# Second attention of a two-layer block: probabilities times values as fp32 products on one fp32 copy of each strip

## The diff under test

The values are kept as one fp32 tensor, without a low part and without GpSimd's copies of a tile. The transposed probabilities of a strip are copied once, to fp32: VectorE copies strips 1 and 3, ScalarE strips 0 and 2 (by the parity of s). The product of each head is one fp32 product. The idle product now stands in the middle of every group, in all four strips, and the loop over tiles on TensorE is written out in full.

```diff
@@ first attention @@
-                pe.wait_ge(a_vl, k.t + 1)
+                pe.wait_ge(a_vc, k.t + 1)
...
-                act.copy(v1h[:, k.t, :, 0:DH],
+                act.copy(v1[:, k.t, :, 0:DH],
...
-            def a_v_low(k):
-                dve.wait_ge(a_vc, k.t + 1)
-                tt(v1l[:, k.t, :, 0:DH], bank(4 + k.p)[:, D:2 * D].rearrange("p (h e) -> p h e", e=DH),
-                   v1h[:, k.t, :, 0:DH], ALU.subtract).then_inc(a_vl, 1)
...
-                                  (AHEAD, a_early_moments), (2, a_v_low), (0, a_stats), (2, a_mask),
+                                  (AHEAD, a_early_moments), (0, a_stats), (2, a_mask),
@@ second attention, GpSimd @@
-                nc.gpsimd.tensor_copy(vch[:, k.p, :, :], v1h[:, k.t, :, :])
-                nc.gpsimd.tensor_copy(vcl[:, k.p, :, :], v1l[:, k.t, :, :]).then_inc(c_vv, 1)
...
@@ second attention, TensorE @@
             def c_values(s):
                 def step(k):
-                    if s > 0:
-                        idle_products(1, bank(k.p)[:, NH * (DH + 1):BLK], gate_row[:, 0:BLK - NH * (DH + 1)])
-                    pe.wait_ge(c_tl, k.t * 4 + (s + 1))
+                    pe.wait_ge((c_tc, c_tl)[s % 2], k.t * 2 + s // 2 + 1)
                     if s == 0:
 
-                        pe.wait_ge(c_ql, min(T, k.t + 2) if isinstance(k.t, int) else k.t + 2)
-                        pe.wait_ge(c_vv, k.t + 1)
+                        pe.wait_ge(c_ql, min(T, k.t + 2))
                     for c in range(DC):
                         for par in range(2):
                             h = c * NBD + 2 * s + par
                             at = (2 * c + par) * P
-                            terms = ((pTh, vch), (pTh, vcl), (pTl, vch))
-                            for m, (a, v) in enumerate(terms):
-                                last = mm(bank(k.p)[:, h * (DH + 1):(h + 1) * (DH + 1)],
-                                          a[:, s % 2, at:at + P], v[:, k.p, h, :],
-                                          start=(m == 0), stop=(m == len(terms) - 1))
+                            last = mm(bank(k.p)[:, h * (DH + 1):(h + 1) * (DH + 1)],
+                                      pT[:, s % 2, at:at + P], v1[:, k.t, h, :], start=True, stop=True)
+                        if c == 0:
+                            idle_products(1, bank(k.p)[:, NH * (DH + 1):BLK], gate_row[:, 0:BLK - NH * (DH + 1)])
                     last.then_inc(c_v, 1)
...
-            steps(pe, T, stages)
+            steps(pe, T, stages, peel=T)
@@ second attention, ScalarE @@
-                    act.copy(pTh[:, s % 2, :], bank(2 + s % 2)).then_inc(c_tc, 1)
+                    act.copy(pT[:, s % 2, :], bank(2 + s % 2)).then_inc(c_tc, 1)
...
-                stages.append(((s + 1) // 4, c_ptcopy((s + 1) % 4)))
+                if s % 2 == 1:
+                    stages.append(((s + 1) // 4, c_ptcopy((s + 1) % 4)))
@@ second attention, VectorE @@
-            def c_low(s):
+            def c_turned(s):
                 def step(k):
-                    dve.wait_ge(c_tc, k.t * 4 + (s + 1))
-                    tt(pTl[:, s % 2, :], bank(2 + s % 2), pTh[:, s % 2, :], ALU.subtract).then_inc(c_tl, 1)
+                    dve.wait_ge(c_t, k.t * 4 + (s + 1))
+                    nc.vector.tensor_copy(pT[:, s % 2, :], bank(2 + s % 2)).then_inc(c_tl, 1)
...
-                stages.append((1, c_low(s)))
+                if s % 2 == 1:
+                    stages.append((1, c_turned(s)))
```

More of the change, by code:

```diff
@@ L155, in block_program @@
         gwT = sb("gwT", [P, DC, E])
-        v1h = sb("v1h", [P, T, NH, DH + 1], f16)
-        v1l = sb("v1l", [P, T, NH, DH + 1], f16)
+        v1 = sb("v1", [P, T, NH, DH + 1])
         rs = sb("rs", [P, 8, T])
@@ L220, in block_program @@
         khl = [take([2, DC, P], f16) for _ in range(2)]
-        vch, vcl = take([2, NH, DH + 1], f16), take([2, NH, DH + 1], f16)
         pr1 = take([2, 4 * P])
-        pTh, pTl = take([2, 4 * P], f16), take([2, 4 * P], f16)
+        pT = take([2, 4 * P])
         o1 = take([2, NH, DH])
@@ L293, in block_program @@
         ln_root = sem("ln_root")
-        a_xn, a_tr, a_trc, a_qk, a_qkc, a_v, a_vc, a_vl = [
-            sem(n) for n in ("a_xn", "a_tr", "a_trc", "a_qk", "a_qkc", "a_v", "a_vc", "a_vl")]
+        a_xn, a_tr, a_trc, a_qk, a_qkc, a_v, a_vc = [
+            sem(n) for n in ("a_xn", "a_tr", "a_trc", "a_qk", "a_qkc", "a_v", "a_vc")]
         folded, folded_c = sem("folded"), sem("folded_c")
@@ L317, in block_program @@
         st_done = sem("st_done")
-        c_xn, c_tr, c_trc, c_q, c_qc, c_ql, c_kh, c_kl, c_k, c_vv = [
-            sem(n) for n in ("c_xn", "c_tr", "c_trc", "c_q", "c_qc", "c_ql", "c_kh", "c_kl", "c_k", "c_vv")]
+        c_xn, c_tr, c_trc, c_q, c_qc, c_ql, c_kh, c_kl, c_k = [
+            sem(n) for n in ("c_xn", "c_tr", "c_trc", "c_q", "c_qc", "c_ql", "c_kh", "c_kl", "c_k")]
         c_s, c_sm, c_e, c_t, c_tc, c_tl, c_v, c_fin = [
@@ L458, in _ @@
             nc.gpsimd.memset(causal[:, :], 0.0).then_inc(pool_step, 1)
-            nc.gpsimd.memset(v1h[:, :, :, DH:DH + 1], 1.0)
-            nc.gpsimd.memset(v1l[:, :, :, DH:DH + 1], 0.0)
+            nc.gpsimd.memset(v1[:, :, :, DH:DH + 1], 1.0)
             nc.gpsimd.memset(ones[:, :], 1.0).then_inc(pool_step, 1)
@@ L648, in c_power @@
                                         ALU.pow).then_inc(norm_r, 1)
-            steps(pool, T, [(2, values), (0, add), (4, c_power), (3, later_keys)], peel=T)
+            steps(pool, T, [(0, add), (4, c_power), (3, later_keys)], peel=T)
             pool.wait_ge(d_am, 1)
```

## The computation

```python
x = x + _L0_xattn_ref(_layernorm(x), ctx_1024, ctx_1024, L0_xattn_w_q, L0_xattn_w_k, L0_xattn_w_v, 1)
x = x + _L0_ffn_ref(_layernorm(x), L0_ffn_w12, L0_ffn_w3, L0_ffn_gate_w)
x = x + _L1_xattn_ref(ctx_1024, _layernorm(x), ctx_1024, L1_xattn_Wk, L1_xattn_Wq, L1_xattn_Wv)
x = x + _L1_ffn_ref(_layernorm(x), ...)

# _L1_xattn_ref, after the projections kh, qh, vh (N_HEADS = 16, D_HEAD = 16)
scores = jnp.einsum('bqhd,bkhd->bhqk', qh, kh) / np.sqrt(D_HEAD)
attn = jax.nn.softmax(scores, axis=-1)
out = jnp.einsum('bhqk,bkhd->bqhd', attn, vh)
```

## Where the time went without the edit

| what | value |
|---|---|
| time, median of 3 runs | 538.19 us (535.84 to 538.54) |
| the profiled execution | 541.07 us, its span 539.4 us |
| busy over the span | PE 444.8, PEld 361.5, DVE 432.8, ACT 307.8, POOL 296.7 us |
| first attention, 40 to 60 us | PE 17.15, DVE 17.60, ACT 14.01 us busy of 20, granted clock 1.00 |
| end of the first attention, 100 to 120 us | granted clock 0.50 |
| second attention, 345 to 452 us | PE 93.73, DVE 99.69, ACT 98.16, POOL 78.51 us busy of 107, granted clock 0.98 |

### Its profile

The page is one execution under the profiler, slowest core; times in us unless marked ns, Lnnn a source line. Parts: engine busy times, 40 slices in busy tenths (PEclk is TensorE's granted clock), DMA queues, the critical chain, the costliest instruction groups (busy, mean ns, idle before and its releaser), DMA issues.

```text
span 539.4 us, 14064 instructions
## 1 busy us (share of the span) xinstructions
PE 444.8 (82%) x5022; PEld 361.5 (67%) x5022; DVE 432.8 (80%) x992; ACT 307.8 (57%) x770; POOL 296.7 (55%) x478
## 2 busy tenths in 40 slices
PE   3978887956899999999999846988888892777684
PEld 2867776852799999999999733776767662322242
DVE  1779886457699889998899634899999987999893
ACT  2656666416234554345536334899999996365660
POOL 6355578521476766766665359488888841000054
PEclk9899998556899999999999975899999996899988
DMA  7565662222121132211322197200000000000012
GB/s 259 205 201 186 202 202 81 88 51 59 43 63 60 59 104 77 67 60 59 113 68 59 50 192 120 43 21 19 20 19 20 10 2 1 0 0 0 2 58 98
DMA packets 31158, 41.04 MB, mean 76 GB/s; under 512 B 5552, under 2 KB 26320, under 8 KB 31120
## 3 DMA queue, kind: packets, MB, share of 16 engines
q1 hardware_dynamic: 23168, 26.83, 15.5%
q0 software_dynamic: 6912, 13.41, 10.1%
q10 hardware_dynamic: 1040, 0.35, 0.3%
HBM read 31.26 MB, written 9.32 MB: 75 GB/s over the span
## 4 chain that ended last, share of the span: by engine, by line
PE 38%; DVE 22%; ACT 14%; issue 11%; DMA 8%; POOL 3%; DVEq 1%; ACTq 1%; SPq 1%; POOLq 0%
PE ps L792 17%; PE ps L803 7%; ACT region_w L1129 6%; DMA region_r<-in_ctxT 3%; ACT region_w L1138 3%; DVE nm L1517 2%; DVE region_w L1621 2%; DVE region_w L1303 2%; PE ps L676 2%; DMA clips<-in_clip_down 2%; DVE region_w L1643 1%; PE ps L707 1%; PE ps L745 1%; PE ps L736 1%; DVE region_w L1524 1%
## 5 line engine op out<-in xcount | busy, mean ns | idle before, releaser
L792 PE MATMUL ps<-region_r,region_x 128*128 128x128 f16 x1872 | 112.5, 221 | 3.3 <-DVE region_x L1431 1.7
L792 PEld LDWEIGHTS ps<-region_r,region_x 128*128 128x128 f16 x1872 | 109.1, 99 | 5.2 <-issue 2.4
L1129 ACT ACTIVATE region_w<-ps,nm 128x128 f32<-128x128 f32 x256 | 77.3, 435 | 6.9 <-DVE nm L1517 6.9
L558 POOL DMA_INDIRECT planes<-region_r,dest_i x39 | 48.7, 1250 | 42.1 <-DVE region_r L1424 42.1
L1067 ACT ACTIVATE region_r<-ps 128x512 f32<-128x512 f32 x39 | 23.3, 598 | 76.1 <-PE ps L792 76.1
L803 PE MATMUL ps<-region_r 128*128 128x256 f16 x468 | 57.5, 273 | 1.9 <-DVE region_r L1418 1.9
L551 POOL DMA_INDIRECT xg_row<-rows_kept,source_i x39 | 39.6, 1014 | 33.6 <-DVE source_i L1390 17.5
L1524 DVE TENSOR_TENSOR region_w<-ps,region_w 128x512 f16<-128x512 f32 x64 | 43.9, 686 | 7.6 <-ACT region_w L1138 5.1
L803 PEld LDWEIGHTS ps<-region_r 128*128 128x128 f16 x468 | 44.1, 98 | 6.6 <-DVE region_r L1437 2.1
L1517 DVE TENSOR_REDUCE nm<-ps 128x4 f32<-128x512 f32 x64 | 43.5, 681 | 4.7 <-PE ps L874 4.7
L1138 ACT CAST region_w<-ps 128x512 f16<-128x512 f32 x64 | 42.6, 665 | 3.4 <-PE ps L884 3.3
(11 more groups left out here) (254 smaller groups left out, 1058.7 us busy)
## 6 DMA issues: line engine op xcount, KB each, us to landing
region_x<-in_experts SPq DMA_DIRECT2D x10, 768.0 KB, 4.5
stage<-in_experts SPq DMA_DIRECT2D x6, 768.0 KB, 4.4
xs<-in_x SPq DMA_DIRECT2D x4, 512.0 KB, 9.0
region_r<-in_ctxT SPq DMA_DIRECT2D x16, 128.0 KB, 4.3
rows_kept<-region_x SPq DMA_DIRECT2D x16, 128.0 KB, 2.2
region_w<-in_ctxT SPq DMA_DIRECT2D x16, 128.0 KB, 2.1
out_x<-region_r SPq DMA_DIRECT2D x16, 128.0 KB, 1.7
xs<-planes POOLq DMA_DIRECT2D x2, 768.0 KB, 11.3
```

What stands on the lines that cost most here:

```text
L558: pool.indirect_dma_start(out=planes[:, :], in_=y_out[:, n % 2, :], in_offset=None, out_offset=bass.IndirectOffsetOnAxis(ap=dest_i[:, n:n ...
L792: last = mm(bank(1 + 2 * k.p + n // HC)[:, n % HC * P:(n % HC + 1) * P], w[:, c, n * P:(n + 1) * P], xgT[:, k.p, (a + c) * P:(a + c + 1) * P],
L1129: last = act.activation(pr1[:, s % 2, j * P:(j + 1) * P], bank(4 + s)[:, j * P:(j + 1) * P], ACT.Exp, bias=nm1[:, s, j:j + 1])
```

## Measured

Slower: a run takes 19.3% more time than it did.

The changed kernel takes 640.73 us (639.94 to 642.75, 4 runs) against 538.37 us; the ratio is 1.1926, 95% interval 1.1886 to 1.1966. The change makes the kernel slower by 19%; 546.5 us was forecast. The profiled execution has a span of 638.2 us.

What follows compares the result with a forecast made beforehand. TensorE was to bound the second attention at 8.0 us a tile: 538.2 us plus 12, less 3.7 (3 from the first attention, 0.7 from a shorter tail), gives 546.5 us, range 539 to 553.

Steps and rivals of the forecast that it cites:

- The step that failed: Second attention, TensorE: eight fp32 loads plus the idle product take about 1.0 us a group, adding 2.1 us a tile.
- The direction, slower: Whole kernel: slower than 538.2 us, given a chance of 0.75, against 0.11 for same and 0.14 for faster.
- TensorE becomes the bound: Second attention: TensorE's occupancy rises from 5.9 to 8.0 us a tile and bounds it, +12 us over 15 tiles.
- The relief: Second attention: halved strip copies take about 1.5 us a tile off VectorE and 1.3 off ScalarE.
- The cost of fp32 at full clock: Second attention, TensorE: each fp32 product is two passes with a weight load each, at a pitch of 0.11 us.
- The first attention: First attention: loses VectorE's subtraction, 0.43 us a tile, on the chain to the next context load; 3 us given back.
- The strongest alternative: Second attention: fp32 loads hide behind neighbouring products, TensorE fits about 6.9 us a tile, kernel near 531 us; faster 0.14.
- the upper end of the range: Whole kernel: the slowest time in the forecast range, 553 us.

## Looking back

### Why the prediction was wrong

**The main cause: TensorE stayed at half clock through the whole stage.** The prediction took every duration of the second attention at the full clock that the kernel before has there, added the longer fp32 products to TensorE, and came to 8.0 us a tile and 546.5 us. The changed kernel took 640.73 us, because TensorE's granted clock was 0.50 (1.2 GHz) from the start of the stage at 320 us to its end at 550 us, and a tile took 14.2 us instead of 7.2. With one burst of 40 products that nothing reads in the first group of the stage, the clock rose to 1.00 (2.4 GHz), stayed there for the other tiles, and the kernel took 548.56 us, ratio to the kernel before 1.0166 (1.0125 to 1.0207). The stage then took 135.1 us, about 6 of them for the burst, against 230.7. So, as an estimate from these runs, about 230.7 - (135.1 - 6) = 102 us of the 105 that the stage lost are the clock, and some 4 us are what the change costs at full clock.

**The step that failed.** The prediction added load time to TensorE and left the clock as it was; it did not ask whether the new stream would still bring the clock up. The direction, slower, was forecast, but the reason given for it makes up about 4 us of the 105. Both kernels enter the stage at 0.50. Before the change, with twelve fp16 products to a group, the clock rose at about 342 us, 17 us behind the first product. After it, TensorE has no gap in its records from 330 to 550 us and the clock never rose. The Trainium skill, on its page "TensorE: Matmul & The Clock Gate" (Part 1: The HAM clock gate), says that the half rate is the default and that recent activity of TensorE releases it. The rise before the change fits that; after it, 220 us of records without a gap stayed at 0.50, so being recorded as busy was not enough here. The same stream held 1.00 for 115 us once the clock had been raised, so it ran on at either level, and the level from which it started decided.

**Which part of the change did it.** With three fp16 products for each fp32 one (the low parts left out), and the single copies, the middle idle product and the written-out loop all kept, the clock rose within the first tiles and the kernel took 519.04 us, ratio 0.9659 (0.9584 to 0.9734). So the other parts of the change do not lose the clock by themselves; it takes the fp32 products. With the fp32 products and their loads kept but 68 columns in each instead of 17, the clock rose by 340 us and the kernel took 546.08 us, 1.0142 (1.0085 to 1.02). So the fp32 loads alone do not lose it either; it takes the few columns in the products behind them. More idle products did not stand in for them: with three in each group instead of one, the clock stayed at 0.50 and the kernel took 667.43 us, 1.2404 (1.2339 to 1.247). Why three idle products to a group fail where wider products succeed stays open; no run measured what the chip counts.

**TensorE becomes the bound: right.** VectorE and ScalarE were forecast to stop bounding the stage. At full clock behind a burst, a tile had TensorE busy for all of its 7.62 us, VectorE for 6.15 and ScalarE for 6.11. The relief was smaller than forecast, though: the prediction took 1.5 us a tile off VectorE and 1.3 off ScalarE, and they fell by 0.8 (from 6.94) and 0.6 (from 6.73). On VectorE two operations of 0.69 us did go, but the scaling in the normalisation of each tile took 0.69 us on average behind a burst instead of 0.41; why is open.

**The cost of fp32 at full clock: too high.** The prediction took 0.11 us for each pass of an fp32 product, from runs of fp32 loads in the first attention, and 8.0 us a tile, 12 us for the stage. At full clock behind a burst, four passes took 0.37 us from their start to the start of what follows, 0.09 us each, and the tile 7.62 us; the stage, less the burst, was about 4 us longer than before. At half clock four passes took 0.72 us, 0.18 each. The same page of the Trainium skill (Weight-path perf modes) says that the fast weight load needs a type other than fp32. The trace agrees in direction: before the change, twelve fp16 loads with their products took 0.30 to 0.47 us from their start to the start of what follows, 0.03 to 0.04 each.

**The first attention: right in mechanism, and its size fits.** VectorE's subtraction was on the chain to the next context load, with 0.43 us a tile, and dropping it was put at 3 us. The last context load starts at 76.02 us instead of 79.77, and at 76.0 to 77.2 in the four other executions with the same first attention: 2.6 to 3.75 us earlier. The second attention starts at 319.54 us instead of 325.37, and at 318.75 to 322.13 in those others; what lies beyond the 3 us was not separated, and before the change there is one profile to compare with.

**The other side.** The strongest alternative that the prediction named was a faster kernel, with fp32 loads hidden behind their neighbours. It did not occur: at full clock the tile was 7.62 us with TensorE busy throughout. A loss beyond the upper end of the range was not among its cases. At the full clock it assumed, its sum of 546.5 us is near the 548.56 measured with the burst. That nearness is partly chance: the burst itself is about 6 us of that, and makes up for most of the 8 us by which the sum had the stage too long.

### What to carry to other kernels

A stage can keep or lose TensorE's full clock by the form of its products, with the same number of loads: here with 68 columns to a product or with 17. When a change swaps products with short loads for products with long loads and few columns, price the stage at half clock as well, and ask whether the stream can raise the clock from the level at which it enters. A TensorE that is recorded as busy without a gap is no sign of a full clock; look at the granted clock of the stage first. Where the stream only holds the clock and doesn't raise it, a few microseconds of dense idle products at the entry can be worth far more than idle products spread through the groups: here a burst of 6 us took the kernel from 640.73 to 548.56 us, and two more idle products in each group took it to 667.43.

### What the runs showed of the hardware

One and the same stream of instructions ran for about 220 us at 0.50 and, behind a burst of about 6 us, for 115 us at 1.00. Twice as fast a clock did not halve its tile: 14.2 us became 7.62, not 7.1. Four passes of the fp32 products nearly halved, from 0.72 to 0.37 us, but twelve score products, from their start to the start of the transposes behind them, went only from 1.39 to 0.76.
